# All four blocks of a tile split for fp32r products in layer four of an adjacency stack, low parts in two slots

## What was changed

In layer four (`L3` in the code) all four blocks of a tile are split, in layer three two as before. The high parts have four slots of four blocks, the low parts eight blocks, which are two slots in layer four and four in layer three; VectorE waits in layer four until the products of the tile two back are done. In layers two and four the denominators reach node layout by four transposes, and VectorE sums the four blocks with a reduction. `POOL` and `ACT` split all four source blocks in layer four.

```diff
+        SPLIT = {L2: 2, L3: 4}
+        with nc.sbuf_tensor("split_hi_t", [P, 4, B, C], F32R) as split_hi_t:
+            with nc.sbuf_tensor("split_lo_t", [P, 8, C], F32R) as split_lo_t:
+                pass
...
+        def quarters(ps):
+            return ps[:, :].rearrange("p (b q r) -> p b q r", b=B, q=B)[:, :, :, 0]
...
-        def split_slot(lower, upper, k):
-            t = (lower, upper)[k % 4 // 2]
-            return t[:, 2 * (k % 2):2 * (k % 2) + 2, :]
+        def split_lo_slot(p, k):
+            slots = 8 // SPLIT[p]
+            return split_lo_t[:, k % slots * SPLIT[p]:(k % slots + 1) * SPLIT[p], :]
...
             def tail3(e, at):
                 if at == 1:
                     pe.wait_ge(den_free, GROUPS + e + 1)
-                    for b in range(B):
-                        last = nc.tensor.matmul(e1[:, b:b + 1], den_s[:, b * P:(b + 1) * P], avg32[:, :], start=True, stop=True)
-                    last.then_inc(den_nat, 1)
+                    transpose4(e1, lambda b: den_s[:, b * P:(b + 1) * P]).then_inc(den_nat, 1)
                     pe.wait_ge(acc_free, 3 * GROUPS + e + 1)
...
-                    for q in (0, 1):
+                    for q in range(B - SPLIT[p]):
                         nc.tensor.matmul(acc[:, :], nat[:, k * B + q, :], ring[:, k % SLOTS, q, :], start=opens and q == 0, stop=False)
                     tail(2 * k + 1)
...
-                    for q in (2, 3):
+                    for q in range(B - SPLIT[p], B):
                         jb = k * B + q
-                        hi, lo = split_slot(t_hi2, t_hi, k)[:, q - 2, :], split_slot(t_lo2, t_lo, k)[:, q - 2, :]
-                        nc.tensor.matmul(acc[:, :], src_hi[:, jb, :], hi, start=False, stop=False)
+                        hi, lo = split_hi_t[:, k % 4, q - B + SPLIT[p], :], split_lo_slot(p, k)[:, q - B + SPLIT[p], :]
+                        nc.tensor.matmul(acc[:, :], src_hi[:, jb, :], hi, start=opens and q == 0, stop=False)
                         nc.tensor.matmul(acc[:, :], src_lo[:, jb, :], hi, start=False, stop=False)
                         mm = nc.tensor.matmul(acc[:, :], src_hi[:, jb, :], lo, start=False, stop=closes and q == 3)
...
-                blk = slice(k * B + 2 * (p > L0), (k + 1) * B)
+                blk = slice(k * B + (B - SPLIT[p] if p > L0 else 0), (k + 1) * B)
...
-                    nc.scalar.activation(split_slot(t_hi2, t_hi, k), ring[:, k % SLOTS, 2:B, :], ACT.Copy).then_inc(split_hi, 1)
+                    nc.scalar.activation(split_hi_t[:, k % 4, 0:SPLIT[p], :], ring[:, k % SLOTS, B - SPLIT[p]:B, :], ACT.Copy).then_inc(split_hi, 1)
...
-                    ts(SC["sgn"], e1[:, 0:B], 0.0, ALU.is_ge, 2.0, ALU.mult)
+                    nc.vector.tensor_reduce(SC["rs"], quarters(e1), AX.X, ALU.add)
+                    dve.drain()
+                    ts(SC["sgn"], SC["rs"], 0.0, ALU.is_ge, 2.0, ALU.mult)
...
-                    nc.vector.tensor_tensor(split_slot(t_lo2, t_lo, k), ring[:, k % SLOTS, 2:B, :],
-                                            split_slot(t_hi2, t_hi, k).bitcast(F32), ALU.subtract).then_inc(split_lo, 1)
+                    if p == L3:
+                        dve.wait_ge(tile_done, (GROUPS + g) * TILES + k - 1)
+                    nc.vector.tensor_tensor(split_lo_slot(p, k), ring[:, k % SLOTS, B - SPLIT[p]:B, :],
+                                            split_hi_t[:, k % 4, 0:SPLIT[p], :].bitcast(F32), ALU.subtract).then_inc(split_lo, 1)
```

More of the change, by code:

```diff
@@ L57, in adjacency_stack @@
         t_lo2 = sb("t_lo2", [P, LAG, C], F32R)
+        dst_row = sb("dst_row", [P, N])
         kept = nc.dram_tensor("kept", [GROUPS * TILES * P, B * C], F32, kind="Internal").ap()
@@ L60, in adjacency_stack @@
         nat_b = sb("nat_b", [P, BLOCKS, D])
-        dst_row = sb("dst_row", [P, N])
         exp_s = sb("exp_s", [P, BLOCKS])
@@ L104, in adjacency_stack @@
         ident = sb("ident", [P, P])
-        avg32 = sb("avg32", [P, 1])
         mhalf = sb("mhalf", [P, BLOCKS])
@@ L342, in tail1_nodes @@
                 pe.wait_ge(den_free, e + 1)
-                for b in range(B):
-                    last = nc.tensor.matmul(e0[:, b:b + 1], den_s[:, b * P:(b + 1) * P], avg32[:, :], start=True, stop=True)
-                last.then_inc(den_ps_ready, 1)
+                transpose4(e0, lambda b: den_s[:, b * P:(b + 1) * P]).then_inc(den_ps_ready, 1)
                 transpose4(e1, lambda b: agg_t[:, b * P:(b + 1) * P]).then_inc(z_nat, 1)
@@ L823, in tail1_new @@
                 dve.wait_ge(den_ps_ready, e + 1)
-                nc.vector.reciprocal(rden[:, :], e0[:, 0:B]).then_inc(rden_ready, 1)
+                nc.vector.tensor_reduce(rden[:, :], quarters(e0), AX.X, ALU.add)
+                dve.drain()
+                nc.vector.reciprocal(rden[:, :], rden[:, :]).then_inc(rden_ready, 1)
                 dve.wait_ge(z_nat, e + 1)
@@ L944, in tail3 @@
                     tt(SC["sgn"], SC["z"], cols(row_sgn, e), ALU.mult).then_inc(sgn_ready, 1)
-                    tt(SC["den"], e1[:, 0:B], SC["z"], ALU.mult)
+                    tt(SC["den"], SC["rs"], SC["z"], ALU.mult)
                     dve.drain()
@@ L1121, in _ @@
                              pattern=[[-1, P]], channel_multiplier=1).then_inc(const_ready, 1)
-            g_.memset(avg32[:, :], 1.0 / 32)
             g_.memset(halves, 0.5)
```

## The program it belongs to

```python
XW = mobius_matvec(W, X)
sq = jnp.sum(XW * XW, axis=-1, keepdims=True)
gamma = 2.0 / jnp.maximum(1.0 - sq, EPS)
nominator = A_hat @ (gamma * XW)
denominator = _clamp_abs(A_hat @ (gamma - 1.0))
two_mean = nominator / denominator
m = mobius_scalar_mul(0.5, two_mean)
r = A_hat.sum(-1, keepdims=True)
AXW = mobius_scalar_mul(r, m)
return expmap0(jax.nn.relu(logmap0(AXW)))
```

## Baseline

| what | before |
|---|---|
| median of 3 runs | 1284.08 us (1283.31 to 1286.56) |
| profiled execution: its own time, its span | 1285.37 us, 1283.6 us |
| PE busy | 1207.4 us (94%) |
| DVE busy | 847.3 us (66%) |
| ACT busy | 706.6 us (55%) |
| POOL busy | 374.7 us (29%) |
| mean granted TensorE clock | 0.992 |
| HBM over the span | 265 GB/s |

### Profiler output for the unedited kernel

The page is one execution under the profiler, slowest core; times in us unless marked ns, Lnnn a source line. Parts: engine busy times, 40 slices in busy tenths (PEclk is TensorE's granted clock), DMA queues, the critical chain, the costliest instruction groups (busy, mean ns, idle before and its releaser), DMA issues. The chain is left out here.

```text
span 1283.6 us, 19428 instructions
## 1 busy us (share of the span) xinstructions
PE 1207.4 (94%) x5388; PEld 692.7 (54%) x5388; DVE 847.3 (66%) x1686; ACT 706.6 (55%) x1645; POOL 374.7 (29%) x334
## 2 busy tenths in 40 slices
PE   5999899999998999999999999999999999999995
PEld 4777777777776333333333346666655444444442
DVE  5665665655657989999999955666666444454442
ACT  5866666666666565566464345555545534444442
POOL 4644444444444222333323541111213100000000
PEclk9999999999999999999999999999999999999998
DMA  9999999999999557666676668888787677666661
GB/s 319 316 370 350 334 330 348 345 326 344 350 334 336 168 190 233 196 199 195 195 232 200 200 221 292 294 295 294 281 294 275 219 249 241 243 246 234 245 238 48
DMA packets 115531, 340.74 MB, mean 265 GB/s; under 512 B 7728, under 2 KB 17200, under 8 KB 99120
## 3 DMA queue, kind: packets, MB, share of 16 engines
q1 hardware_dynamic: 108672, 337.67, 76.9%
q10 hardware_dynamic: 6832, 2.76, 0.8%
HBM read 271.19 MB, written 69.21 MB: 265 GB/s over the span
## 5 line engine op out<-in xcount | busy, mean ns | idle before, releaser
L1061 DVE TENSOR_TENSOR t_lo<-t_ps,t_hi 128x512 fp32r<-128x512 f32 x256 | 171.7, 686 | 146.1 <-ACT t_hi L746 145.8
L457 PE MATMUL acc_ps<-att_p,nat_a 128*128 128x512 f32 x512 | 242.2, 609 | 19.5 <-POOL att_p L1212 10.8
L1009 DVE TENSOR_TENSOR t_lo<-ring,t_hi 128x1024 fp32r<-128x1024 f32 x128 | 162.1, 1268 | 128.2 <-ACT t_hi L679 123.7
L1182 POOL TENSOR_TENSOR t_out<-t_hi,t_lo 128x512 f32<-128x512 f32 x128 | 166.9, 1306 | 198.9 <-DVE t_lo L1061 186.3
L679 ACT ACTIVATE t_hi<-ring 128x1024 fp32r<-128x1024 f32 x128 | 134.9, 1055 | 137.9 <-DMA ring<-kept 137.8
L457 PEld LDWEIGHTS acc_ps<-att_p,nat_a 128*128 128x128 f32 x512 | 90.8, 190 | 164.4 <-issue 129.1
L746 ACT ACTIVATE t_hi<-t_ps 128x512 fp32r<-128x512 f32 x256 | 148.7, 601 | 35.5 <-PE t_ps L494 33.0
L494 PE MATMUL t_ps<-ident,ring 128*128 128x128 f32 x1024 | 156.3, 277 | 9.0 <-DMA ring<-in_adj_dram 9.0
L494 PEld LDWEIGHTS t_ps<-ident,ring 128*128 128x128 f32 x1024 | 130.4, 143 | 44.7 <-issue 9.8
L1052 DVE SCALAR_TENSOR_TENSOR att_w<-t_ps,exp_ms,ring 128x512 f32<-128x512 f32 x224 | 153.1, 739 | 0.0
L1212 POOL TENSOR_TENSOR att_p<-att_w,ring 128x512 f32<-128x512 f32 x64 | 84.1, 1315 | 220.6 <-DVE att_w L1052 202.1
(11 more groups left out here) (171 smaller groups left out, 1532.3 us busy)
## 6 DMA issues: line engine op xcount, KB each, us to landing
ring<-in_adj_dram SPq DMA_DIRECT2D x128, 1024.0 KB, 7.1
ring<-kept SPq DMA_DIRECT2D x128, 1024.0 KB, 4.8
kept<-t_out SPq DMA_DIRECT2D x128, 512.0 KB, 8.2
x_all<-in_x_dram SPq DMA_DIRECT2D x8, 256.0 KB, 9.0
out_dram<-x_new ACTq DMA_DIRECT2D x8, 256.0 KB, 5.5
w_nat<-in_L_gnn_W_ih_dram ACTq DMA_DIRECT2D x1, 192.0 KB, 4.2
w_nat<-in_L_gnn_W_hh_dram ACTq DMA_DIRECT2D x1, 192.0 KB, 6.7
w_nat<-in_L_gnn_W_msg_dram ACTq DMA_DIRECT2D x1, 64.0 KB, 2.9
```

What stands on the lines that cost most here:

```text
L457: nc.tensor.matmul(acc_ps[:, :], nat_a[:, jb, :], att_p[:, jb % PBUFS, :], start=jb == 0, stop=jb == BLOCKS - 1).then_inc(att_mm, 1)
L1009: nc.vector.tensor_tensor(split_slot(t_lo2, t_lo, k), ring[:, k % SLOTS, 2:B, :], split_slot(t_hi2, t_hi, k).bitcast(F32), ALU.subtract).t ...
L1061: nc.vector.tensor_tensor(t_lo[:, jb % LAG, :], t_ps[jb % LAG][:, :], t_hi[:, jb % LAG, :].bitcast(F32), ALU.subtract).then_inc(lo_ready, 1)
L1182: g_.tensor_tensor(t_out[:, k % 2, jb % B, :], t_hi[:, jb % LAG, :].bitcast(F32), t_lo[:, jb % LAG, :].bitcast(F32), ALU.add).then_inc(hal ...
```

## Timing with the edit

The kernel needs nearly the same time, 0.32% less.

| what | before | after |
|---|---|---|
| median | 1283.34 us (1280.30 to 1286.56, 20 runs) | 1279.69 us (1272.53 to 1285.56, 20 runs) |
| ratio, 95% interval | | 0.9968 (0.9955 to 0.9981) |
| profiled execution: its own time, its span | 1285.37, 1283.6 us | 1275.90, 1274.1 us |
| mean granted TensorE clock | 0.992 | 0.990 (0.981 to 0.990 over the 20 runs) |

The kernel became 0.3% faster, 3.65 us by the medians. Here is the head of the page of after.

The account below looks back on a forecast made before the run. TensorE was taken to bound layer four. Seven groups save 7.7 us, the first saves 2.7 and gives back about 3.5, cheaper transposes give back about 1: 8 us less, 1276 us, range 1267 to 1288.

Parts of the forecast that it names:

- TensorE sets the pace, and a tile saves 0.3 us: Layer four: TensorE bounds an ordinary tile of 4.30 us; turning two f32 blocks into split ones saves about 0.3 us.
- The wider conversion on ScalarE and subtraction on VectorE fit beside it: Layer four: both double in width, to 1.95 us on ScalarE and 2.35 on VectorE, within a tile of 4.0 us.
- A group saves 1.1 us: Layer four: a group goes from 35.7 to 34.6 us; seven groups save 7.7 us.
- The first tile of a group: Layer four, start of a group: from denominator to denominator 5.6 us before, 6.0 expected.
- the wait for the copy of the denominators: Start of a layer four group: two f32 blocks no longer cover ScalarE's copy, so TensorE waits about 0.8 us.
- The stop behind VectorE's two long steps: Layer four: TensorE waits about 0.9 us in a group at VectorE's two tail steps of over 2 us each.
- The first group gives back 3.5 us against 2.7 saved: Layer four's first group: 2.7 us saved in products, about 3.5 given back in its longer chain.
- the longer chain to the last source tile: Layer four's first group: the chain up to its last source tile grows and costs about 3.5 us.
- Cheaper transposes give back about 1 us: Layer three's tails: cheaper transposes give back about 1 us.
- The way to the other side: Layer four: two low slots stop TensorE 2 to 3 us in every group, kernel 1289 us; slower had chance 0.16.

Follow-up runs that it names:

- both remedies: Changed kernel with two split blocks a tile in layer four's first group and GpSimd's source tiles 3 to 6 behind the last normalisation: 1265.82 us, ratio 0.9880.

## Review

### Why the predicted time held and the account of the first group did not

**The cause of what was measured.** Splitting all four blocks makes seven of layer four's eight groups 2.1 us shorter each, 14.7 us in all, and its first group about 9.5 us longer in one trace and 12 in another. What is left in layer four, with the 0.5 us by which the end is shorter, is 3 to 6 us, and the medians fell by 3.65 us (1283.34 to 1279.69, ratio 0.9968). The loss is in waits of TensorE at the seam with layer three: 5.7 us for its last normalisation, which GpSimd's wider subtractions hold up on VectorE, 3.0 for the last source tile and 1.8 for the last addition, and behind them products at the lower clock. With the first group left at two split blocks and GpSimd's source subtractions moved behind the last normalisation, the kernel took 1265.82 us, ratio 0.9880, and its first group 35.6 us where it takes 35.5 without any change.

**TensorE sets the pace, and a tile saves 0.3 us: right.** An ordinary tile went from 4.30 to 3.95 us, 0.35 us less.

**The wider conversion on ScalarE and subtraction on VectorE fit beside it: right.** Estimated were 1.95 us on ScalarE and 2.35 on VectorE, measured are 1.92 and 2.29.

**A group saves 1.1 us: right in direction, half of the real size.** Two terms of the sum were too dear. The first tile of a group was put at 6.0 us and takes 5.61: the wait for the copy of the denominators is 0.81 us as forecast, but two rounds of transposes take TensorE 0.82 us from start to first product, and not the 1.2 that 6.0 leaves beside that wait and a tile of 3.96. The stop behind VectorE's two long steps was put at 0.9 us in a group and is 0.30. The group fell from 35.66 to 33.57 us.

**The first group gives back 3.5 us against 2.7 saved: wrong, and the step that failed.** It lost about 9.5 us on balance, not 0.8. The prediction counted only the longer chain to the last source tile. That wait is there, 3.0 us. What it left out is that GpSimd's source subtractions double in width exactly where layer three's last tail runs, and that VectorE and GpSimd hold each other up. The normalisation of that tail took 2.81 us before, 4.94 with the wide subtractions beside it, and 1.11 once they were moved behind it, which alone took the kernel from 1280.92 to 1275.62 us and its first group to 42.8 us. The trace before already showed it: four instructions of 0.34 us in the median took 2.81 us beside four of GpSimd. TensorE waited 5.7 us for the result, and the slow normalisation is not all of it: with two split blocks a tile instead of four in the first group, so two f32 blocks again ahead of the transposes and narrower subtractions on VectorE, the wait was 3.2 us while the normalisation was as slow as ever (4.95). Which of the two shortened the wait is not shown. The third wait, 1.8 us, is for the addition that stands behind a wide subtraction in VectorE's order.

**The clock was left out.** TensorE came out of some of these waits at the lower of its two levels, 1.2 GHz rather than 2.4, with a product every 0.43 us rather than 0.23, for a time that differed from run to run: two traces of the same kernel have a first group of 44.1 us with one low stretch and of 46.8 us with three, and the same other groups. Over the runs of the changed kernel the mean granted clock was 0.981 to 0.990, and 0.987 to 0.995 for the kernel before; but that mean also holds the first 50 us (granted 0.86 in one of the two traces and 0.97 in the other) and short low stretches in layer two, so it does not size the loss in the first group. By "TensorE: Matmul & The Clock Gate", section "HAM oscillation — how this bites in real kernels", of the Trainium skill, waits for data can bring the low clock back in the middle of a kernel; the trace agrees, with 0.66 granted from 990 to 1000 us where TensorE waits 5.7 us and then starts again. With two split blocks in the first group a wait of 3.2 us was followed by the full clock.

**Cheaper transposes give back about 1 us: not borne out.** The prediction placed them in layer three's tails; the transposes are new in those of layers two and four. With the averaging products put back the kernel took 1280.73 us beside 1280.92.

**The way to the other side**, that two low slots stop TensorE for 2 to 3 us in every group, did not come: 0.3 us.

**The total** was forecast at 1276 us and measured at 1279.69. It lies inside the range by luck as much as by insight: a gain too small by 1 us in each of seven groups stood against a loss too small by 9 us in the first, and the saving itself, 3.65 us, is under half of the 8 us forecast. What stays open is how much of the run-to-run spread is the clock's, as only two of the changed kernel's executions have a trace, and how the shorter wait with a two-block first group divides between the f32 blocks and the narrower subtractions.

### What to carry to other kernels

When a change widens work on GpSimd, look at what VectorE does at the same moment and not only at GpSimd's own idle time: here four instructions of 1.11 us together became 4.94. A loop that gains in its steady state can lose it at its seam with the stage before, so cost the first group by itself, with the tail of the other stage in it. The form that is cheapest in the steady state need not be the best at a seam: with the older two-block form kept in the first group alone the kernel took 1272.56 us rather than 1280.92.

### What the runs showed of the hardware

- The contention goes both ways. Three subtractions of 128x512 on GpSimd took 8.33 us beside VectorE's wide ones, four took 9.04 in another run, and four took 4.92 beside VectorE's small instructions. One VectorE subtraction of 128x2048 went from 2.29 to 4.87 us beside one of GpSimd.
- A wait of 1.8 us on TensorE was followed by the lower clock in one trace (0.83 granted from 980 to 990 us) and by the full clock in another of the same kernel. Over the seven traces that hold the change, waits of 4.3 to 5.8 us around layer four's first group went with a low clock in four cases of four, waits of 1.7 to 3.2 us in five of nine. No low stretch lies in that group where there was no such wait (the kernel before, and the one with both remedies).
- One layer's end varies by a few microseconds in code that no kernel here changed: layer two's first aggregation product starts at 409.8 to 413.9 us over eight traces, so two single traces can't be subtracted below that.
